# Two of 25 gathered columns of a message layer are picked by TensorE instead, between four parts of the projection

**Trace summary.** The page is one execution under the profiler, slowest core; times in us unless marked ns, Lnnn a source line. Parts: engine busy times, 40 slices in busy tenths (PEclk is TensorE's granted clock), DMA queues, the critical chain, the costliest instruction groups (busy, mean ns, idle before and its releaser), DMA issues. The chain is left out here.

```text
span 11658.3 us, 161734 instructions
## 1 busy us (share of the span) xinstructions
PE 8873.5 (76%) x44423; PEld 4949.6 (42%) x44423; DVE 6949.6 (60%) x7451; ACT 2552.1 (22%) x2473; POOL 8617.9 (74%) x9040
## 2 busy tenths in 40 slices
PE   3555555444544459999999999936999999999992
PEld 2444444333333334444444444413444444444441
DVE  5554545111111138887777777744888777777774
ACT  1222222222222112222222222211222222222220
POOL 6777777777777667777777777766777777777775
PEclk8666666555555569999999999966999999999996
DMA  5333333333333212222222222221222222222222
GB/s 140 81 81 78 83 78 81 81 79 82 78 83 78 54 39 68 68 68 68 68 68 65 68 68 67 66 52 36 71 68 68 68 65 68 68 65 68 68 67 64
DMA packets 544660, 825.34 MB, mean 71 GB/s; under 512 B 338537, under 2 KB 343244, under 8 KB 535114
## 3 DMA queue, kind: packets, MB, share of 16 engines
q0 software_dynamic: 288992, 313.48, 14.9%
q10 hardware_dynamic: 75996, 339.97, 7.6%
q1 hardware_dynamic: 179118, 167.17, 6.4%
HBM read 462.89 MB, written 361.81 MB: 71 GB/s over the span
## 5 line engine op out<-in xcount | busy, mean ns | idle before, releaser
L1476 POOL DMA_INDIRECT stream<-att_table,idx x4092 | 3874.4, 947 | 1248.4 <-issue 1248.4
L819 POOL DMA_INDIRECT work<-relu_table,idx x3094 | 2933.6, 948 | 952.4 <-issue 943.5
L864 PE MATMUL psum<-work,ident 128*128 128x512 f32 x1000 | 743.7, 899 | 1681.8 <-DMA work<-relu_table,idx 1378.5
L999 DVE TENSOR_TENSOR_SCAN work<-work,psum 128x1664 f32<-128x1664 f32 x125 | 452.6, 3621 | 2606.2 <-ACT psum L899 2606.2
L1476 POOL DMA_INDIRECT work<-att_table,idx x1346 | 1275.2, 947 | 453.4 <-issue 409.9
L1494 PE MATMUL psum<-h_nodes,dst_hi 128*128 128x476 bf16 x6000 | 1269.9, 366 | 186.7 <-DVE dst_hi L1566 186.4
L1494 PE MATMUL psum<-h_nodes,dst_lo 128*128 128x476 bf16 x6000 | 1259.5, 364 | 0.0
L1494 PE MATMUL psum<-h_nodes,one_hot 128*128 128x476 bf16 x6000 | 1258.5, 364 | 0.0
L856 PE MATMUL psum<-w_edge,stream 65*128 65x64 f32 x6250 | 1072.4, 349 | 179.2 <-ACT psum L899 179.2
L856 PEld LDWEIGHTS psum<-w_edge,stream 65*128 65x128 f32 x6250 | 1033.1, 261 | 340.8 <-ACT psum L899 339.1
L864 PEld LDWEIGHTS psum<-work,ident 128*128 128x128 f32 x1000 | 295.0, 325 | 1957.0 <-DMA work<-relu_table,idx 1273.0
(11 more groups left out here) (270 smaller groups left out, 9911.2 us busy)
## 6 DMA issues: line engine op xcount, KB each, us to landing
edge_rows<-work ACTq DMA_DIRECT2D x250, 900.0 KB
work<-att_table SPq DMA_DIRECT2D x7936, 0.3 KB
stream<-in_edge_attr SPq DMA_DIRECT2D x125, 800.0 KB
edge_sums<-work ACTq DMA_DIRECT2D x125, 800.0 KB, 3.5
stream<-att_table,idx POOLq DMA_INDIRECT x4092
work<-relu_table SPq DMA_DIRECT2D x3968, 0.2 KB
work<-relu_table,idx POOLq DMA_INDIRECT x3094
work<-att_table,idx POOLq DMA_INDIRECT x1346
```

Source lines behind the costliest of these rows:

```text
L819: pool.indirect_dma_start(rows_g[q][:, t, :], None, m.relu_table, bass.IndirectOffsetOnAxis(m.idx[:, q, t:t + 1], 0)).then_inc(gathered[q] ...
L864: last_one = nc.tensor.matmul(proj[:, (t - lo) * D:(end - lo) * D], m.ident[:, :], rows_g[q][:, t:end, :].rearrange("p g c -> p (g c)"), s ...
L999: nc.vector.tensor_tensor_scan(sums[k].rearrange("p c g -> p (c g)"), keeps.rearrange("p c g -> p (c g)"), terms.rearrange("p c g -> p (c ...
L1476: pool.indirect_dma_start(rows_g[q][:, t, :], None, m.att_table, bass.IndirectOffsetOnAxis(m.idx[:, q, t:t + 1], 0)).then_inc(gathered[q], 16)
```

**Timings so far.**

| what | value |
|---|---|
| time, median of 3 runs (lowest to highest) | 11637.88 us (11636.06 to 11639.77) |
| profiled execution, and its span | 11660.12 us, 11658.3 us |
| busy share: TensorE, VectorE, ScalarE, GpSimd | 76%, 60%, 22%, 74% |
| stretch of the 125 groups of layer 0 | from about 80 us to about 4000 us |
| us 400 to 1400, 32 groups: projection matmuls (L856), busy | 249.9 us |
| us 400 to 1400: identity matmuls (L864), 512, 320 and 256 wide, busy | 129.9, 40.6 and 33.7 us |
| us 400 to 1400: counting matmuls (L873), 50 in each group, busy | 116.1 us |
| scan (L999) | 3.62 us each |
| writing the sums in order (L903), expanding `keep` (L895) on ScalarE | 3.24 and 1.55 us each |
| attention, us 5000 to 6000: mask of the picked rows (L1572), spreading the run numbers (L1486, L1562) | 0.65 us; 0.27 us for each of 6 matmuls, and 0.54 us |

**Reference program.**

```python
h = relu(layer_norm(x))
x = x + L0(h)            # message layer: the change acts here
h = relu(layer_norm(x))
x = x + L1(h)            # two attention layers

def L0(h, src, dst, edge_attr):
    e_proj = edge_attr @ Wl + bl                  # 400000 x 64 by 64 x 64
    msg = relu(h[src] + e_proj)
    agg = segment_sum(msg, dst, num_segments=12500)
    return (h + agg) @ Wn + bn
```

**Modification.** In layer 0 GpSimd gathers 23 columns of a group instead of 25 (22 where single-row DMAs fetch one). Columns 23 and 24 are picked by TensorE. For that, `h_nodes` and `x_nodes` are overwritten with the split table, the one-hot matrices and scratch, before the loop, and are loaded again from DRAM after it. Projection goes through one bank of PSUM in four parts, and the two picks of the next group stand between them; both use a single PSUM bank for the picked rows. The counting one-hots are made in turns of 2, 1, 2, 1 groups of columns instead of 2, and so the first part of the layer lasts 80 groups (`QHALF` is 20 instead of 15).

```diff
+COUNTS = (2, 1, 2, 1)
+QHALF = (GROUPS - 1) // sum(COUNTS)
+PICKS_0 = 2
+FEW_0 = G - PICKS_0
...
+RELU_PARTS = slices((7, 14, 14, 14, 14, 7, 14, 14))[::-1]
...
-    SPLIT = ((0, 13), (13, G))
-    proj = m.psum[:, 0:13 * D]
+    SPLIT = ((0, 7), (7, 13), (13, 19), (19, G))
+    proj = m.psum[:, 0:7 * D]
+    ps_rows = m.psum[:, 512:512 + RUN * D].rearrange("p (r c) -> p r c", r=RUN)
...
# GpSimd
-                for t in range(tiles_of(q, last, G)):
+                for t in range(tiles_of(q, last, FEW_0)):
                     pool.indirect_dma_start(rows_g[q][:, t, :], None, m.relu_table,
...
# TensorE
+            def spread_lane(g):
+                pe.wait_ge(m.lane_ready, g + 1)
+                for c in range(PICKS_0):
+                    done = nc.tensor.matmul(ps_lane[:, c, :], lane[:, c, :], m.ident[:, :], start=True, stop=True)
+                done.then_inc(m.spread, 1)
+
+            def pick(g, c, first=0, end=RUNS):
+                if first == 0:
+                    pe.wait_ge(m.hot_ready, PICKS_0 * g + c + 1)
+                    pe.wait_ge(taken, PICKS_0 * g + c + 1)
+                for b in range(first, end):
+                    pieces = m.relu_pieces(slice(b * RUN, (b + 1) * RUN))
+                    for piece in range(PIECES):
+                        done = nc.tensor.matmul(ps_rows, hots[c][:, b, :], pieces[:, :, piece, :],
+                                                start=b == 0 and piece == 0, stop=b == RUNS - 1 and piece == PIECES - 1)
+                if end == RUNS:
+                    done.then_inc(m.picked, 1)
+
+            def project_part(q, g, i, part, last):
+                k = q % 2
+                lo, hi = SPLIT[part]
+                if part == 0:
+                    pe.wait_ge(attr_in[k], 16 * (2 * i + q // 2 + 1))
+                pe.wait_ge(relued, SPLITS * g + part + 1)
+                for t in range(lo, hi):
+                    nc.tensor.matmul(proj[:, (t - lo) * D:(t - lo + 1) * D], attr[k][:, t, :], m.w_edge[:, :],
+                                     start=t == lo, stop=False)
+                if part == 0:
+                    pe.wait_ge(gathered[q], 16 * tiles_before(q, i, last, FEW_0))
+                if part == SPLITS - 1:
+                    pe.wait_ge(combined, PICKS_0 * (g + 1))
...
+                nc.tensor.matmul(proj[:, 0:(hi - lo) * D], m.ident[:, :], rows_g[q][:, lo:hi, :].rearrange("p g c -> p (g c)"),
+                                 start=False, stop=True).then_inc(projected, 1)
+
             def project(q, g, i, last=False):
...
+                project_part(q, g, i, 0, last)
+                if not last:
+                    pick(g + 1, 0, 0, RUNS // 2)
+                project_part(q, g, i, 1, last)
+                if not last:
+                    pick(g + 1, 0, RUNS // 2, RUNS)
+                project_part(q, g, i, 2, last)
+                if not last:
+                    spread_lane(g + 2)
+                    pick(g + 1, 1)
+                project_part(q, g, i, 3, last)
...
             def first(q, g, i):
                 project(q, g, i)
-                for slot in range(2):
-                    count_up(slot, 2 * g + slot + 1)
+                pe.wait_ge(hot, sum(COUNTS) * i + sum(COUNTS[0:q + 1]))
+                for n in range(COUNTS[q]):
+                    nth = sum(COUNTS[0:q]) + n
+                    count_up(nth % 2, sum(COUNTS) * i + nth + 1)
...
# VectorE
+            def make_pick_hot(g, c):
+                dve.wait_ge(m.spread, g + 1)
+                nc.vector.tensor_tensor(hots[c], along(ps_lane[:, c, :], 1, RUNS), along(m.run_of[:, :], 2, P),
+                                        ALU.is_equal).then_inc(m.hot_ready, 1)
+
+            def take_picked(q, g, c):
+                dve.wait_ge(m.picked, PICKS_0 * g + c + 1)
+                at = (FEW_0 - FEW + c) * RUN
+                mask = m.pick_mask[:, bass.ds(g, 1), at:at + RUN].rearrange("p g r -> p (g r)")
+                nc.vector.tensor_tensor(chosen, ps_rows, along(mask, 2, D), ALU.mult).then_inc(taken, 1)
+                dve.drain()
+                nc.vector.tensor_reduce(rows_g[q][:, FEW_0 + c, :], chosen.rearrange("p r c -> p c r"), AX.X,
+                                        ALU.add).then_inc(combined, 1)
+                dve.drain()
...
+            def next_picks(q, g):
+                for c in range(PICKS_0):
+                    take_picked((q + 1) % AHEAD, g + 1, c)
+                    make_pick_hot(g + 2, c)
+                lane_of(g + 3)
+
             def first(q, g, i):
-                for slot in range(2):
-                    make_hot(slot, 2 * g + slot, 2 * g + slot + 1)
+                next_picks(q, g)
+                for n in range(COUNTS[q]):
+                    nth = sum(COUNTS[0:q]) + n
+                    make_hot(nth % 2, sum(COUNTS) * i + nth, sum(COUNTS) * i + sum(COUNTS[0:q]) + 2)
                 scan(q, g, i)
 
+            def second(q, g, i, last=False):
+                if not last:
+                    next_picks(q, g)
+                scan(q, g, i)
...
# after the loop, in the next block
+            sp.dma_start(m.h_nodes[:, :, :], m.relu_table.rearrange("(p j) c -> p j c", p=NP)).then_inc(h_in, 16)
+            for p, cols, rows in x_rows:
+                sp.dma_start(m.x_nodes[p, cols, :], rows).then_inc(x_in, 16)
```

More of the change, by code:

```diff
@@ L26 @@
 LOADS = 32
-QHALF = QUADS // 2
+COUNTS = (2, 1, 2, 1)
+QHALF = (GROUPS - 1) // sum(COUNTS)
+PICKS_0 = 2
+FEW_0 = G - PICKS_0
+CUT_0 = 63
 PIECES = 3
@@ L127, in __init__ @@
         self.gathered = [ctx.enter_context(nc.semaphore(f"gathered{q}")) for q in range(AHEAD)]
+        self.lane_ready, self.spread, self.hot_ready, self.picked = (
+            ctx.enter_context(nc.semaphore(name)) for name in ("lane_ready", "spread", "hot_ready", "picked"))
+        self.first_piece, self.first_rest, self.second_piece, self.split = (
+            ctx.enter_context(nc.semaphore(name)) for name in ("first_piece", "first_rest", "second_piece", "split"))
         self.turn = ctx.enter_context(nc.semaphore("turn"))
@@ L205, in pieces, with relu_pieces, relu_picks @@
         return v[:, J.start * n:J.stop * n].rearrange("p (j s c) -> p j s c", s=PIECES, c=ACC)
+    def relu_pieces(self, J):
+        n = PIECES * D
+        if J.stop <= CUT_0:
+            v = self.h_nodes[:, :, :].rearrange("p j c -> p (j c)").bitcast(BF16)
+        else:
+            v, J = self.x_nodes[:, :, :].rearrange("p j c -> p (j c)").bitcast(BF16), slice(J.start - CUT_0, J.stop - CUT_0)
+        return v[:, J.start * n:J.stop * n].rearrange("p (j s c) -> p j s c", s=PIECES, c=D)
+    def relu_picks(self):
+        v = self.x_nodes[:, :, :].rearrange("p j c -> p (j c)")
+        at = (NJ - CUT_0) * PIECES * D // 2
+        n = RUNS * P // 2
+        hots = [v[:, at + c * n:at + (c + 1) * n].bitcast(BF16).rearrange("p (b e) -> p b e", e=P) for c in range(PICKS_0)]
+        at += PICKS_0 * n
+        lane = v[:, at:at + PICKS_0 * P].rearrange("p (c e) -> p c e", e=P)
+        at += PICKS_0 * P
+        return hots, lane, v[:, at:at + RUN * D].rearrange("p (r c) -> p r c", c=D)
     def run_hots(self):
@@ L699, in message_edges @@
     ranges_in = sem("ranges_in")
+    combined = sem("combined")
+    ew_free = sem("ew_free")
+    rest_ready = sem("rest_ready")
+    taken = sem("taken")
     fix_in = sem("fix_in")
@@ L714, in message_edges @@
     zeros = m.area(at, 500)
-    pick_src = m.area(at + 500, GROUPS, PICKS, dt=I32)
-    pick_place = m.area(at + 500 + GROUPS * PICKS, GROUPS, PICKS)
-    SPLIT = ((0, 13), (13, G))
-    proj = m.psum[:, 0:13 * D]
-    terms = m.psum[:, 1024:1024 + D * W].rearrange("p (c g) -> p c g", c=D)
-    BANK = 8
-    READY = 8
-    lanes = m.psum[:, 3072:3072 + LO]
+    pick_place = m.area(at + 500, GROUPS, PICKS)
+    src_all = ew_all.bitcast(I32)
+    SPLIT = ((0, 7), (7, 13), (13, 19), (19, G))
+    SPLITS = len(SPLIT)
+    proj = m.psum[:, 0:7 * D]
+    ps_rows = m.psum[:, 512:512 + RUN * D].rearrange("p (r c) -> p r c", r=RUN)
+    terms = m.psum[:, 1024:1024 + D * W].rearrange("p (c g) -> p c g", c=D)
+    ps_lane = m.psum[:, 3072:3072 + PICKS_0 * P].rearrange("p (c e) -> p c e", c=PICKS_0)
+    rests = [m.psum[:, at_rest:at_rest + 14 * D].rearrange("p (j c) -> p j c", c=D) for at_rest in (1024, 2048)]
+    hots, lane, chosen = m.relu_picks()
+    READY = AHEAD * SPLITS
+    lanes = m.psum[:, 3840:3840 + LO]
     ps_count = m.psum[0:HI, 3584:3584 + LO]
@@ L740, in message_edges @@
     count, start, found, empty = (m.stat[0:NP, i, :] for i in range(4))
[L741 to L744, removed]
+    ps_ends = m.psum[0:ACC, 3072:3072 + 2 * P].rearrange("p (a b) -> p a b", a=2)
+    ps_ext = m.psum[0:D, 3328:3328 + 2 * PROJ].rearrange("p (a b) -> p a b", a=2)
+    ps_c = m.psum[:, 3488:3488 + 2 * H].rearrange("p (a b) -> p a b", a=2)
+    ps_w = m.psum[:, 3496:3497]
     with nc.Block() as blk:
@@ L760, in _ @@
```

(129 more changed lines are left out.)

50 lines of the change are left out of this document (18 added, 32 removed).

**Forecast.** The prediction took a loop of TensorE and VectorE to bound layer 0's first 80 groups: 1020 us more there, 50 in the other 45 groups and perhaps 30 for splitting the table gave 12700 us, between 12350 and 13100.

**After the run.** The kernel now needs 8.6% more time.

The kernel after took 12634.79 us (median of 4 runs, 12629.47 to 12655.98) against 11638.83 us for the kernel before: a ratio of 1.0857, 95% interval 1.0844 to 1.087, so 996 us slower. The profile is of an execution with a span of 12654.2 us. So where times of different experiments are subtracted, some 17 us can come from that; the ratios are free of it.

What follows compares the result with a forecast made beforehand.

Steps and rivals of the forecast that it cites:

- The step that GpSimd is the bound before, and two columns less save 350 us: Layer 0: gathers on GpSimd take 31.3 us a group; two columns less make it 28.5, 350 us less over 125 groups.
- The price of a pick: Layer 0, TensorE: a 448-wide pick matmul costs 0.197 us at full clock, the 84 of two picks 16.6 us.
- The loop of TensorE and VectorE: First 80 groups of layer 0: TensorE 28 to 31 us, then VectorE 13.3; 44 us a group taken, 1020 us more.
- The other 45 groups: Rest of layer 0: scan, writing out, `keep` and relu outlast TensorE by about 4 us; 32.5 us a group, 50 us more.
- Start and end: Around layer 0's loop: splitting the table adds perhaps 30 us ahead; loading the nodes again hides behind their gathers.
- The strongest other way: Layer 0: one-hots made while TensorE picks, GpSimd stays the bound, 350 us less, about 11300 us; chance of faster 0.05.

**Why the prediction was right.**

**Main cause of the measured outcome.** In layer 0, VectorE takes both picks, which TensorE has to finish first, and only then makes the counting one-hots (in the turn above the last pick from 1028.82 us, the one-hots from 1032.68), which TensorE needs before it can go on. The two engines take turns. With the picks' handling and the one-hots exchanged on VectorE, and nothing else altered, the kernel took 12012 us in place of 12635, and a turn 33.1 us in place of 40.9. With the picks left out, and everything else of the change kept, it took 11674 us against 11639 to 11656 before. So the picks cause the loss, and some 620 of its 996 us come from that order. The rest is of the same kind, on ScalarE: with its `keep` and relu moved ahead of its writing out as well, the kernel took 11442 us, some 560 to 570 less again, which is more than all that was left of the loss.

**The step that GpSimd is the bound before, and two columns less save 350 us.** It was read rightly that two gathers fewer save GpSimd's time. The size was a little off: 25 gathers of 1.251 us were charged (31.3 us) where 24.75 are issued (31.0 us); the scans step by 30.6 us. In the trace of the kernel before the gathers follow one another at 1.25 us through the whole layer, from 61 to 3939 us, so GpSimd was indeed the bound. Two gathers less in each of 125 groups are 313 us, not 350. The saving itself is real: with the one-hots ahead of the picks and ScalarE's `keep` and relu ahead of its writing out, a group takes 28.7 us over the layer, GpSimd's own pace is 28.5, and the kernel takes 11442 us, 0.983 of the kernel before.

**The price of a pick.** 0.197 us was scaled from 0.210 us for the wider attention pick (granted clock 1.00 in us 5000 to 6000 of the kernel before); the groups of instructions show 0.207 us (273.7 us by 1323) for the runs of nodes whose table pieces lie in `h_nodes`, and 0.200 us (145.9 by 729) for the rest. At a granted clock of 1.00, in the turn shown above, 21 of the first kind took 4.13 us, 0.197 each, and 15 of the rest 3.00 us, 0.200 each; the 21 from 1046.18 us took 6.03 us, with the clock at 0.50 up to 1048.25 and 0.78 from there to 1052.25. Together: 17.2 us for the 84 of a turn, where 16.6 were forecast.

**The loop of TensorE and VectorE.** Forecast were 28 to 31 us for TensorE and 13.3 us for VectorE, 44 taken. Measured: 40.94. VectorE's share is 10.2 us in a turn with one counting one-hot and 16.2 with two, 13.2 on average, so TensorE's is 27.7 (its whole busy time in a turn, 29.7 us, also holds the fourth part of the projection, which runs beside VectorE's work). The mechanism was right. The term that was mis-sized is TensorE's, which was taken at the upper end, 31 us, because the clock might stay low. That end prices three parts of the projection at 11 us, from rows of the kernel before at a granted clock of 0.63; in the kernel after, at 0.83, they are busy for 7.8 us a turn (252.1 us for 24.5 groups, 19 of 25 columns). Counting went the other way, 3.9 us a turn (97.7 us by 950, times 37.5) where 2.7 was forecast. In windows cut to the phases of a turn of the kernel after, the granted clock was 0.52 while counting behind the wait of 14.25 us (us 1000.65 to 1005.80), and 1.00 over the projection and picks that followed (to 1030.60). Behind the next wait, of 8.25 us, it was 0.50 while counting (1038.90 to 1041.50), 0.64 over the next projection and first pick matmuls (to 1053.30), and 1.00 over the picks and projection after them (to 1070.00). The 50 counting matmuls took 5.35 us in the first of these, and 2.96 us with the one-hots made first and no wait before them, where the granted clock was 1.00 (us 1028.02 to 1030.80 of that kernel); on average over us 1000 to 2000 one of them costs 0.103 and 0.060 us.

**The other 45 groups.** The prediction named a loop over scan, writing out, `keep` and relu, and 32.5 us a group, with TensorE waiting some 4 us for it. Measured: 32.75 against 30.66 before, 92 us in all, and TensorE waits 3.7 us a turn for the relu (147.6 us in 1300). That this loop is real, and not just TensorE's work, was shown by moving `keep` and the relu ahead of the writing out: the turn here fell from 32.5 to 27.0 us, and the kernel from 12012 to 11442, with the same instructions. What the prediction did not see is that this loop lies just under the other one in the first 80 groups too, where it holds the turn at 33.1 us once the one-hots are out of the way.

**Start and end.** Splitting the table was put at 30 us; the first scan came 50 us later. With the picks left out, and the split kept, it came 19 us later; of the other 31 us, 12 are the order on VectorE (with the one-hots first, the first scan came 12 us earlier), and the rest goes with the first picks; the trace was not taken apart there. The nodes' reload is hidden, as forecast (13 us more behind the last scan). The part between the two halves grew from 54 to 81 us, which the prediction left out. Some 12 us of that can be read in the trace: five one-hots there stand 9.1 us apart, as each waits 3.0 us for the count before it, and 6.0 us before.

**The sum.** The terms of the forecast add up to 1100 us more than before, and 996 were measured. That it came so close is in part luck, as errors cancelled: the first part cost 815 us where 1020 were forecast, while the other groups cost 92 in place of 50, the start 50 in place of 30, and the part between (27) and what follows the last scan (13) were not counted.

**The strongest other way** was 11300 us, were GpSimd to stay the bound. The order in the diff excluded it. With both orders mended the kernel reached 11442. By the profiles it is 218 us shorter than the kernel before and not 350. Of the 132 us between, the later first scan is 39, the longer part between 27, the time behind the last scan 8, and 58 are the turns, which save 292 us in all (79 of 29.00 and 44 of 26.96 us, against 59 of 30.62 and 64 of 30.66). 350 was never to be had: 250 gathers of 1.251 us are 313.

**What stays open.** Between the turns of 40.9 and 33.1 us, TensorE's busy time stayed (29.7 and 29.9 us) although the granted clock over the stretch rose from 0.83 to 0.91, so what the turn lost is waiting. From 33.1 to 29.0 us, 2.2 of the 4.1 us are busy time (29.9 to 27.7) and the rest waiting. That the clock alone took the 2.2 us is not shown: no run holds the clock while it changes the order. Of the 27 us that the part between grew by, some 15 were not traced. The kernel with the scan ahead of the one-hots was run once.

**What to carry to other kernels.**

When work moves from a full engine to one with time to spare, busy shares don't tell whether it fits (here TensorE was busy 72% and VectorE 49% of us 900 to 1400, and a turn was 10.3 us longer): write down, for each engine's queue, what each step waits for, and add up the closed loops. A helper engine should first do what others will wait for and does not depend on them, and only then what waits for them. Here two such exchanges of order, with no instruction added or dropped on any engine, were worth some 1190 us (12635 to 11442).

**What the runs showed of the hardware.**

The granted clock moved with the waits. In us 900 to 1400 the same instructions had a clock of 0.78 with the scan ahead of the one-hots, 0.83 in the kernel after, 0.91 with the one-hots first and 0.97 with both mended, as the turns went from 46.0 to 29.0 us. TensorE's busy time in a turn went 31.0, 29.7, 29.9, 27.7 us. Putting the one-hots first gave back nothing beyond the wait: the counting matmuls, no longer behind the wait, fell from 3.9 to 2.3 us a turn, but the picks, now behind the wait for the relu, rose from 17.2 to 18.2 us, and the projection with its identity matmuls from 10.3 to 11.2. Taking ScalarE's writing out (3.3 us, with 0.6 us of idling behind it) out of the second loop left TensorE no wait over 2.7 us in us 1000 to 2000, and it shortened the turn by 4.1 us in the first part and by 5.6 us after it.
